# Routed rows transposed blockwise on VectorE instead of by TensorE

## What was changed

The block's 512 feature columns are loaded by four transfers, one for each 32-partition quadrant of the buffer, and the 16 combine weights by a fifth. Transfer a takes columns 128a to 128a+127 of all 128 rows and puts the rows' four groups of 32 beside one another on partitions 32a to 32a+31. One VectorE instruction then transposes all 32x32 squares into the PSUM bank that TensorE wrote before. Since the features come out in another order, the host reorders the columns of the experts' `w1` to match. The lookups of `w_need` and `w_col`, the wait for split weights and the halving of the combine weight go from ScalarE's queue to VectorE's.

```diff
--- before.py
+++ after.py
@@ -44,6 +44,9 @@
 W2_AT = KC * CW
 NFOLD = 12
 NSTEP_B = NG * B
+QUAD = 32
+NQUAD = P // QUAD
+LOADS = NQUAD + 1
 LN_EPS, RMS_EPS = 1e-5, 1e-6
 SCALE, CAP = DH ** -0.5, 50.0
 NEG = -1e38
@@ -1118,9 +1121,6 @@
                         hook(slots[1])
                 shared(pe, shared_step)
 
-                def transposed(par, done):
-                    transposes(pe, TX_, lambda c: xin[par][:, c * P:(c + 1) * P], done)
-
                 def first_at(par, at, half_, out_, done):
                     n = 0
                     for c in range(KC):
@@ -1151,9 +1151,6 @@
                     if back:
                         pe.wait_ge(hid_done, NSH + i)
                         hidden_transposes(pe, HT_)
-                    if nxt:
-                        pe.wait_ge(x_in[1 - par], 8 * (i + 1 - (1 - par)) + 16)
-                        transposed(1 - par, trS)
                     if front:
                         first_at(par, at, 1, UP[par], u_done)
                     if back:
@@ -1166,8 +1163,6 @@
 
                 pe.wait_ge(table_out, 5)
                 pe.wait_ge(added, NSH)
-                pe.wait_ge(x_in[0], 16)
-                transposed(0, trS)
                 block_step(0, 0, True, True, True, False)
                 with pe.Fori(1, NBLK - 3, 2) as i:
                     at = block_step(i, 1, True, True, True, True)
@@ -1303,23 +1298,19 @@
 
                 def load(i, par, rounds_):
                     act.wait_ge(rounds, rounds_)
-                    act.dma_start(xin[par], xg[bass.ds(i * P, P), :]).then_inc(x_in[par], 16)
-
-                def weights_for(i):
-                    return act.value_load(w_need[0:1, bass.ds(i, 1)], min_val=HB, max_val=E * HB)
-
-                def split_hi(i, par, need):
-                    act.wait_ge(w_ready, need)
+                    rows = xg[bass.ds(i * P, P), :]
+                    for a in range(NQUAD):
+                        act.dma_start(xin[par][a * QUAD:(a + 1) * QUAD, 0:D].rearrange("t (q c) -> t q c", q=NQUAD),
+                                      rows[:, a * P:(a + 1) * P].rearrange("(q t) c -> t q c", q=NQUAD))\
+                            .then_inc(x_in[par], 16)
+                    act.dma_start(xin[par][:, D:DW], rows[:, D:DW]).then_inc(x_in[par], 16)
+
+                def split_hi(par):
                     act.activation(xT[:, par, 0, :], TX_[:, :], ACT.Copy).then_inc(xs_hi, 1)
-                    col = act.value_load(w_col[0:1, bass.ds(i, 1)], min_val=D, max_val=DW - 1)
-                    act.activation(cc[:, par:par + 1], xin[par][:, bass.ds(col, 1)], ACT.Copy, scale=0.5)\
-                        .then_inc(cc_done, 1)
 
                 def block_step(i, par, front, nxt, two, three, back):
                     if two:
                         rounds_ = rounds_for(i + 2)
-                    if nxt:
-                        need = weights_for(i + 1)
                     if back:
                         act.wait_ge(ht_done, NSH + i)
                         hidden_hi(act, HT_)
@@ -1333,7 +1324,7 @@
                         load(i + 2, par, rounds_)
                     if nxt:
                         act.wait_ge(trS, i + 2)
-                        split_hi(i + 1, 1 - par, need)
+                        split_hi(1 - par)
                     if three:
                         act.wait_ge(cc_done, i + 2)
                         load(i + 3, 1 - par, TOPK)
@@ -1349,7 +1340,7 @@
                 for par in range(2):
                     load(par, par, rounds_for(par))
                 act.wait_ge(trS, 1)
-                split_hi(0, 0, weights_for(0))
+                split_hi(0)
 
                 block_step(0, 0, True, True, True, False, False)
                 with act.Fori(1, ROUNDS_BY, 2) as i:
@@ -1703,11 +1694,23 @@
                     dve.tensor_tensor(xT[:, par, 1, :], TX_[:, :], xT[:, par, 0, :].bitcast(F32),
                                       ALU.subtract).then_inc(xs_lo, 1)
 
+                def turn(i, par):
+                    dve.wait_ge(x_in[par], LOADS * 8 * (i - par) + LOADS * 16)
+                    dve.transpose(TX_[:, :], xin[par][:, 0:D].rearrange("p (q k c) -> p k q c", q=NQUAD, k=KC))\
+                        .then_inc(trS, 1)
+                    col = dve.value_load(w_col[0:1, bass.ds(i, 1)], min_val=D, max_val=DW - 1)
+                    dve.tensor_scalar(cc[:, par:par + 1], xin[par][:, bass.ds(col, 1)], 0.5, None, ALU.mult)\
+                        .then_inc(cc_done, 1)
+                    return dve.value_load(w_need[0:1, bass.ds(i, 1)], min_val=HB, max_val=E * HB)
+
                 def block_step(i, par, front, nxt, load_, back):
                     if back:
                         dve.wait_ge(hT_hi, NSH + i)
                         hidden_lo(dve, HT_)
                     if nxt:
+                        dve.wait_ge(xs_lo, i + 1)
+                        need = turn(i + 1, 1 - par)
+                        dve.wait_ge(w_ready, need)
                         dve.wait_ge(xs_hi, i + 2)
                         split_lo(1 - par)
                     if front:
@@ -1718,6 +1721,9 @@
                         dve.wait_ge(ht_done, NSH + i)
                         dve.wait_ge(cc_done, i + 1)
                         hidden(dve, i, UP[par], cc[:, par:par + 1])
+                dve.wait_ge(added, NSH)
+                dve.wait_ge(table_out, 5)
+                dve.wait_ge(w_ready, turn(0, 0))
                 dve.wait_ge(xs_hi, 1)
                 split_lo(0)
                 sparse(dve, block_step)
@@ -1748,7 +1754,8 @@
     for h in range(2):
         ups.append(np.concatenate([sw1[h * I:(h + 1) * I], sw1[(2 + h) * I:(3 + h) * I]], axis=0))
         downs.append(sw2[:, h * I:(h + 1) * I])
-    ups += [a["L0_ffn_w1"][e] for e in range(E)]
+    by_quad = np.arange(D).reshape(NQUAD, KC, QUAD).transpose(1, 0, 2).reshape(-1)
+    ups += [a["L0_ffn_w1"][e][:, by_quad] for e in range(E)]
     downs += [a["L0_ffn_w2"][e] for e in range(E)]
     for up, down in zip(ups, downs):
         w2 = np.concatenate([down.T, np.zeros((IP - I, D), np.float32)], axis=0)
```

## What the kernel has to compute

```python
x = x + _L0_attn_ref(_layernorm(x), ...)           # 16 heads of 128
x = x + _L0_xattn_ref(16, 128, 512, w, u, _layernorm(x), ctx)
x = x + _L0_ffn_ref(_layernorm(x), gate_w, w1, w2, shared_w1, shared_w2)

def _L0_ffn_ref(x, gate_w, w1, w2, shared_w1, shared_w2):
    xf = x.reshape(-1, 512)
    shared_out = _silu_and_mul(xf @ shared_w1.T) @ shared_w2.T
    probs = softmax(xf @ gate_w.T)                 # 16 experts
    routing_weights, selected = top_k(probs, 6)
    combine = zeros((T, 16)).at[arange(T)[:, None], selected].add(routing_weights)
    gate_up = einsum('th,eoh->teo', xf, w1)        # w1: 16 x 704 x 512
    act = _silu_and_mul(gate_up)
    moe_out = einsum('te,tei,ehi->th', combine, act, w2)
    return moe_out + shared_out
```

## The kernel as it stood

| | before |
|---|---|
| median of 3 runs | 2074.18 us (2072.45 to 2075.94) |
| profiled execution | 2074.07 us, span 2071.9 us |
| TensorE busy, whole span | 1947.1 us (94%) |
| VectorE / ScalarE / GpSimd busy | 922.9 / 872.9 / 1016.7 us |
| 1450 to 1500 us: TensorE busy, clock | 37.96 of 50 us, 0.83 |
| 1500 to 1600 us: TensorE / VectorE / ScalarE busy | 100.00 / 33.74 / 33.02 us |

### One profiled run, no edit

The page is one execution under the profiler, slowest core; times in us unless marked ns, Lnnn a source line. Parts: engine busy times, 40 slices in busy tenths (PEclk is TensorE's granted clock), DMA queues, the critical chain, the costliest instruction groups (busy, mean ns, idle before and its releaser), DMA issues.

```text
span 2071.9 us, 38759 instructions
## 1 busy us (share of the span) xinstructions
PE 1947.1 (94%) x11528; PEld 1750.5 (84%) x11529; DVE 922.9 (45%) x1974; ACT 872.9 (42%) x1991; POOL 1016.7 (49%) x1068
## 2 busy tenths in 40 slices
PE   6999999999999999999799976888799999999998
PEld 5888888888888888888689865878699999999997
DVE  4644444444556566656674531222233333333332
ACT  4654445444656657566551121222233332333232
POOL 5544444432455455446760336554533333488885
PEclk9999999999999999999899987998899999999999
DMA  8778787778887797885533455554443443499899
GB/s 322 236 252 270 266 267 261 265 251 316 302 307 283 285 349 284 300 313 167 183 115 102 150 197 168 169 182 133 167 136 126 126 126 124 134 214 221 192 215 242
DMA packets 188976, 451.56 MB, mean 218 GB/s; under 512 B 21696, under 2 KB 21952, under 8 KB 188864
## 3 DMA queue, kind: packets, MB, share of 16 engines
q1 hardware_dynamic: 135392, 339.89, 48.3%
q0 software_dynamic: 21504, 51.13, 10.5%
q10 hardware_dynamic: 31968, 59.12, 8.8%
HBM read 276.13 MB, written 173.92 MB: 217 GB/s over the span
## 4 chain that ended last, share of the span: by engine, by line
PE 83%; another core or an unknown queue 4%; DMA 4%; issue 2%; DVE 2%; ACT 2%; POOL 1%; ACTq 1%; SPq 0%; POOLq 0%; DVEq 0%
PE bank L1128 20%; PE bank L986 16%; PE bank L1138 11%; PE bank L1033 8%; PE bank L1010 8%; PE bank L167 6%; PE bank L581 4%; PE bank L591 3%; DMA xT<-xT_att 3%; PE bank L1019 3%; PE bank L1041 2%; PE bank L598 2%; PE bank L1052 1%; DMA xT_att<-xT 1%
## 5 line engine op out<-in xcount | busy, mean ns | idle before, releaser
L1128 PE MATMUL bank<-w_hi,xT 128*128 x1776 | 478.2, 332 | 10.5 <-DVE xT L1703 8.8
L986 PE MATMUL bank<-w_hi,xT 128*128 128x512 f32 x1024 | 359.0, 412 | 12.4 <-DMA xT<-xT_att 9.9
L1128 PEld LDWEIGHTS bank<-w_hi,xT 128*128 128x128 f32 x1776 | 319.3, 191 | 19.2 <-issue 14.5
L608 DVE TENSOR_TENSOR hT<-bank,hT 128x384 fp32r<-128x384 f32 x143 | 79.7, 557 | 519.3 <-ACT hT L605 460.9
L1404 POOL TENSOR_TENSOR rr<-rr,expo 128x4 f32<-128x4 f32 x128 | 129.1, 1008 | 349.7 <-DVE rr L1599 349.4
L1128 PE MATMUL bank<-w_lo,xT 128*128 x888 | 288.2, 325 | 0.0
L1138 PE MATMUL bank<-w_hi,hT 128*128 x666 | 235.2, 408 | 40.7 <-DVE hT L608 25.7
L986 PEld LDWEIGHTS bank<-w_hi,xT 128*128 128x128 f32 x1024 | 196.1, 191 | 57.3 <-issue 12.3
L605 ACT ACTIVATE hT<-bank 128x384 fp32r<-128x384 f32 x143 | 70.2, 491 | 383.5 <-PE bank L598 281.0
L1010 PE MATMUL bank<-w_hi,xT 128*128 128x256 f32 x1024 | 208.8, 289 | 0.0
L986 PE MATMUL bank<-w_lo,xT 128*128 128x512 f32 x512 | 205.1, 401 | 0.0
(11 more groups left out here) (238 smaller groups left out, 4236.1 us busy)
## 6 DMA issues: line engine op xcount, KB each, us to landing
xT<-xT_att SPq DMA_DIRECT2D x126, 512.0 KB, 5.3
w_hi<-w_split SPq DMA_DIRECT2D x64, 512.0 KB, 6.9
w_lo<-w_split SPq DMA_DIRECT2D x64, 512.0 KB, 8.0
xg<-blank SPq DMA_DIRECT2D x111, 264.0 KB, 4.9
yg<-blank SPq DMA_DIRECT2D x111, 256.0 KB, 5.8
raw<-in_weights SPq DMA_DIRECT2D x82, 276.0 KB, 3.2
w_split<-w_hi SPq DMA_DIRECT2D x64, 276.0 KB, 3.5
w_split<-w_lo SPq DMA_DIRECT2D x64, 276.0 KB, 3.8
```

Of the source, the lines that this page charges most:

```text
L986: last = pe.matmul(bank[par][:, :], xT[:, par, a, c * P:(c + 1) * P], w_hl[w][:, fw, c * 512:(c + 1) * 512], start=n == 0, stop=n == 11)
L1128: last = pe.matmul(out_[:, 0:I], xT[:, par, a, c * P:(c + 1) * P], flat(w_hl[w])[:, bass.ds(at + (c * CW + half_ * (I + E)), I)], start=n ...
```

## Timing with the edit

About level: a run takes 0.37% more time than it did.

The kernel after the change takes 2081.38 us (median of 36 runs, 2073.31 to 2089.01), the kernel before 2074.04 us in the runs beside it: ratio 1.0037, 95% interval 1.0026 to 1.0048. It is 7 us slower.

A forecast was written before the change was run, and what follows sets the result against it. It took TensorE, without gaps from 1500 us on, to be the bound. Gains of 24 us (late blocks), 4 (early blocks) and 3 (first 31) made 2074 less 31, 2043 us, range 2022 to 2066.

The forecast's parts named there:

- The transposes leave TensorE: In each routed block, four input transposes and a slowed matmul come off TensorE's queue, gaining 0.44 us per block.
- The early stall: In the first half, load issues ahead of ScalarE's copy delay VectorE's split, stalling TensorE 0.1 to 0.5 us a block.
- 1.4 to 1.8 us: Delay that issuing five loads instead of one was to add on ScalarE's queue in the first half.
- 1366.8: Time in us by which VectorE's split had to end in a first-half block for TensorE not to stall.
- 25 early blocks: First-half blocks in TensorE's gapless stretch from 1500 us, each to gain 0.15 us, 4 us in all.
- 3 us from the first 31: Blocks before 1500 us, where TensorE also waits for weights and scattered rows, were to gain about 3 us together.
- 54 late blocks times 0.44: Second-half blocks, with slack left for VectorE's transpose, were each to gain the whole 0.44 us, 24 us in all.
- the last gathers stay: The final gathers at the kernel's end were to be unchanged, adding no gain or loss to the sum.
- The strongest way to the other side: Transpose taking 2 us, lookups in line on VectorE, or early stall above 1 us: near 2130 us; slower, chance 0.12.

## Looking back

### Why the prediction was wrong

It forecast 2043 us and faster, at a chance of 0.83; the kernel became 0.37% slower. The main cause is the cutting of each block's load into five transfers, issued on ScalarE's queue ahead of the copy that the next block waits for. With the load as one transfer and the rest of the change kept (the columns then lie in the wrong order) the kernel took 2034.7 us, 0.9835 of the time before; with the five transfers put into the kernel before it took 2115.2 us, 1.0204. The five transfers cost 2.0% either way, some 42 us, and the rest of the change gains 1.6%, some 34 us.

**The transposes leave TensorE, 0.44 us a block: right in mechanism, a little large.** Where the loads are issued behind the copy and GpSimd does not gather yet, a block fell from 6.70 to 6.31 us, 0.39 us. VectorE's transpose took 0.72 us against an estimate of 0.7, and it fitted with TensorE free of gaps (90.00 us busy in 90). The Trainium skill, in Vector Engine (DVE) Microarchitecture Reference, section "The reshape front-end and per-opcode configuration", says the 32x32 transpose sustains one element per cycle and lane; the trace agrees in that the 512-column transpose at 0.72 us costs about what the 512-column subtraction does, 0.69.

**The early stall, "0.1 to 0.5 us that eats most of the gain": mechanism right, size wrong, and this is the step that turned the sign.** The prediction started from ScalarE's copy of the rows at 1364.57, added 1.4 to 1.8 us for four more issues, took 0.4 off for the lookups, and added the copy (0.60) and VectorE's split (the subtraction that makes the low parts, 0.69). The split then ends at 1366.9 to 1367.3, where 1366.8 was needed. The term that failed is the 1.4 to 1.8 us. The issues delayed the copy by 1.99 us (2.84 us behind ScalarE's copy of the hidden rows, against 0.85 before): five issues take 2.33 us, each 0.32 to 0.36 us with about 0.15 us of register work behind it, where one took 0.35. With 1.99 in its place the same sum ends at 1367.45, 0.65 us late, and the measured stall is 0.65 (6.96 us a block against 6.31 with one transfer). So instead of the 0.15 us a block that was to be gained, 0.22 was lost (6.96 against 6.74). The other terms held. The 0.4 us was right: the copy of the hidden rows comes 2.56 us behind the block's gate product, 2.98 before. The needed 1366.8 already held the hand-over to TensorE, 0.25 us in the trace. The block can also be added up as a ring, from one gate product to the next: 2.56 us to the copy of the hidden rows, 2.84 to the copy of the input rows, 0.63 to the split, 0.69 for the split, 0.25 to the gate product; 6.97 us.

**"25 early blocks", and 3 us from the first 31: wrong in number and in sign.** The blocks of the first half pay for the late copy also before 1500 us, where TensorE waits for weights now and then: by block 27 the kernel was 8 us behind, by block 58 15 us. The sum had put 7 us of gain there.

**"54 late blocks times 0.44": wrong for the last 36.** The first 17 of them gained 7 us. From about 1830 us on GpSimd's chain of gathers and weights paces the end: 233.2 us before the change, 231.0 after it, and never under 229.1 in any kernel, however fast the blocks. With VectorE's two table lookups moved ahead of its waits, the blocks there fell from 6.70 to 6.35 us, 33 times 0.35 or 12 us of blocks, and the time stayed (2079.1 us, 1.0045 of the time before, against 1.0037). The prediction wrote "the last gathers stay" and took them for a tail; they are a path of 230 us beside the blocks. What speeds up the blocks ahead of the first gather does count: with one transfer for each block, block 75 came 45 us earlier than after the change, and the end 48 us.

Put together, 24, 4 and 3 us were forecast. The profiles show 7 us gained in the late blocks ahead of the gathers, about 3 behind, and 15 lost in the first half: 5.5 us slower. That the rest of the change is worth 34 us by itself, near the 31 forecast, is luck: without the stall most of it comes from the first half, where 7 us were forecast, and only about 11 from the late blocks, where 24 were.

**The strongest way to the other side, a slow transpose or lookups in line on VectorE: not what happened,** though the lookups do stand in line. While GpSimd gathers, the median lookup took 0.79 us instead of 0.31, and late blocks stalled on it. It cost next to nothing, as just said. The prediction's second half of that sentence, the early stall growing past the gain, is what happened; it priced it at over 1 us, and 0.65 us against a block without the stall was enough.

**Place or number?** In the kernel after, with only the order in ScalarE's queue turned so that the five issues stand behind the copy, the time was 2055.0 us, 0.9921 of the time before. That is 24 us of the 42. The packets themselves, three times as many, are not the main cause: with issues behind the copy and no gathers yet, a block took 6.31 us with five transfers and with one. For the 18 us that remain, the trace of that kernel shows ScalarE's queue late with its next copy of hidden rows, and TensorE waiting 0.29 us for it in a block; this share was read, not isolated. The Trainium skill, in DMA: Bandwidth & Descriptors, section "Rules for kernel authors", advises one 128-partition transfer instead of two to disjoint halves of the partitions, because both share the same engines. The runs bear out the advice for five parts, for another reason: five issues held the issuing queue for 2.33 us, 0.47 us each with the register work.

### What to carry to other kernels

Count DMA issues as instructions of the engine that issues them, at their measured length and at their place in its program order; one issue of 0.35 us was harmless there, five that took 2.33 us together turned a gain of 1.6% into a loss. An estimate of the issues that leaves out the register work between them is 10 to 30% too short here (1.4 to 1.8 us for 1.99). When a chain comes near the period of the bounding engine, such a difference decides the sign, so add up the whole ring, hand-overs included. And before giving a gain per block to every block, look for another engine whose own chain runs without gaps to the end: GpSimd read 87% busy (165 of 190 us from 1840 us on, after the change), and yet no faster block shortened its chain below 229.1 us, because 0.30 us passed between one gather and the next.

### What the runs showed of the hardware

- A register lookup from SBUF took 0.31 us in the median on VectorE's queue from 1500 to 1720 us, ahead of GpSimd's indirect gathers, and beside them 0.79 and 0.66 us for the two lookups (1.28 at most). The gathers are not all of it: with both lookups moved to the head of the step, the second took 0.48 us in the median from 1500 to 1720 us, 0.94 at most. What lengthens it there is open. The Trainium skill, in DMA: Bandwidth & Descriptors, section "Latency and other measured facts", gives a floor of about 600 ns for `tensor_load`; the 0.31 us lie under it, and the measurement decides.
- A transfer of 64 KB in 512-byte pieces took its queue as long to issue (0.34 us) as one of 264 KB in whole rows (0.35 us); register work between issues brought four in a row to 1.81 us and five to 2.33.
- VectorE's transpose of 128x512 float32 values from SBUF to PSUM, read in a permuted order of 32-column pieces, took 0.716 to 0.718 us in each instance behind 1500 us.
- GpSimd's indirect gathers with accumulation into SBUF (128 rows of 2 KB) took 1.55 us each and started 1.85 us apart when nothing held them.
